# A decoder layer on eight cores: the last unit's value products, the order of the tail and its banks

## The chip, the cores and the metric

The kernel runs on the eight cores of one Trainium2 chip, one launch. Its time is the device time in microseconds of the slowest core. Each core has TensorE (PE, with its weight loads as PEld), VectorE (DVE), ScalarE (ACT), GpSimd (POOL) and SyncE (SP), and the queues run side by side; semaphores tie them together.

## The reference

A pre-norm decoder layer on x of 4 x 512 x 128 and a context of 4 x 77 x 128, all float32.

```python
x = x + attn(layernorm(x))                    # 16 heads of 8, causal
x = x + xattn(ctx, ctx, layernorm(x))         # one head of 128 over 77 rows
x = x + ffn(layernorm(x))
# attn: scores = relu(q k^T) * R_hat(|i - j|), causal mask, softmax(scores / sqrt(8)), times v, Wo, bo
# R_hat = (1 + exp(v)) / (1 + exp(v - w * |i - j|)) for each head
# xattn: softmax(q k^T / sqrt(128)) v, Wo, bo
# ffn: x_attn = norm(x) attn_w^T + attn_b + x
#      out = gelu(gelu(x_attn w1[e] + b1[e]) w2[e] + b2[e]) next_w^T + next_b), the expert e by block of 128 rows
```

## The kernel before

Each core has one batch (a pair of cores shares it) and two blocks of 128 rows of its own, A and B; a flag tells which of the four blocks those are. The 16 heads are 4 row groups (r) of 4 (g). The first half of the work is eight units: units 0 to 3 hold the scores of block A and of a cross part (two times four tiles of 128 x 128), units 4 to 7 those of block B (four tiles of 128 x 384). For each unit PE makes the scores, VectorE multiplies with the gate and takes maxima (`gates`) and shifts (`shifts`), PE turns the shifted scores (`turn_unit`), ScalarE takes the exponential into `probT` (`prob`), PE multiplies with the values (`values`: the 9 columns of a head's values and a one are stationary, 128 columns of probabilities stream, four heads in four column groups), ScalarE copies the result out of the bank (`o_copy`), PE turns it (`turn_context`) and ScalarE saves it (`ctx_save`). The last unit (7) goes head by head: `last_gate`, `last_shift`, `turn_last`, `last_prob`, and `last_values`, which has the probabilities as stationary operand and streams 9 columns of values, so that the result comes out with rows on partitions (the natural form). `last_x` adds the cross part on PE.

Then the tail, for A (t = 0) and B (t = 1): context sum and division, turn, output product (`attn_out`), scores against 77 keys (`xscore`), softmax (`xmax`, `xprob`, `xrec`), its turn (`xprob_turn`), cross output (`xout`), statistics, two normalised forms of the sum (`fnorm`, `flat`), turn (`fnorm_turn`), attention product (`xattn`), four up products (`up`), gelu (`hidden`), the last product (`next_product`, with w2 and next_w multiplied beforehand and a bias row by `next_bias`), gelu (`act`) and addition (`y`). Every engine's order is written out by hand; `A_AT` says in which unit's loop body A's first tail stages stand, and `stage(name, t)` issues one of them on the engine that has it. `keep_warm(bank, n)` issues n products of the identity that nobody reads (L906). A float32 product shows as two passes on PE, a turn as one.

Lines that are named below: L704 the gates of units 4 to 6; L984 scores of B; L1075 and L1069 values; L1036 `last_values`; L1027 and L1029 `last_x`; L505 `last_prob`; L757 reciprocal of the context sum; L1097 `context_turn`; L1103 the first half of `attn_out`; L572 the copy of the Wo keys (`wo_keys`); L813 the logits of `xmax`; L393 and L397 the reciprocal roots on POOL; L829 `xout_add`; L840 B's `fnorm` on VectorE; L847 `fnorm_copy` and L851 `xattn_copy` on VectorE; L1138 `up`; L1145 `next_bias`; L1151 `next_product`; L855 `y`.

## Time and profile before

| | us |
|---|---|
| median of 3 runs (lowest, highest) | 69.67 (69.48, 71.72) |
| the profiled execution | 69.83 |
| its spans, shortest and longest core | 66.1 and 68.1 |
| busy on core 7: PE, PEld, DVE, ACT, POOL | 58.6, 47.7, 41.7, 35.7, 19.3 |

A span runs from the first to the last instruction of a core. Busy time of PE is modelled, since matmuls are pipelined. In the timeline, start and duration are in microseconds from the span's start, equal instructions that follow each other are merged (x6), and a bracket tells how long the engine stood idle before and what ended that. In the chain of work that ended last, each piece is named by what it was.

### The profile page before, as it was taken

The page shows a single profiled execution, that of the slowest core. Times are in us where ns is not written, and L with a number is a line of the kernel's source. Part 1 is how long each engine was busy: PE and PEld are TensorE (multiplying, and loading weights), DVE is VectorE, ACT ScalarE, POOL GpSimd, SP SyncE. Part 2 cuts the span into 40 slices and gives each one's busy share as a digit, 9 for nine tenths or more (in the row PEclk, how much of TensorE's full clock was granted, in tenths as well). Part 3 has the DMA queues.
Part 4 walks back from the last instruction along what each step waited for, and adds up shares of the span by engine and source line. Part 5 has one row for each costly group of instructions (what it writes and reads, how often), then busy time and mean ns, then how long its engine had stood idle before and what let it go on. Part 6 is the DMA issues. An engine that isn't in the chain of part 4 may idle for free.

```text
span 67.8 us, 1546 instructions; the slowest of 8 cores (66.1 to 68.1 us)
## 1 busy us (share of the span) xinstructions
PE 58.6 (86%) x552; PEld 47.7 (70%) x552; DVE 41.7 (62%) x178; ACT 35.7 (53%) x93; POOL 19.3 (28%) x44
## 2 busy tenths in 40 slices
PE   0996697588799999999999699999999999699940
PEld 0995584486575795868757369489988989488930
DVE  0068423999999495999999979616053554442030
ACT  0807987999363484664837514785032082160810
POOL 6719031970870028200550000130003057400000
PEclk9999999999999999999999999999985556999998
DMA  0699840989955998864000000000000000000011
GB/s 0 202 161 249 247 175 3 153 118 129 122 71 114 326 198 137 170 186 156 5 0 0 10 0 0 0 0 0 10 0 0 0 0 5 0 0 0 0 39 39
DMA packets 6347, 5.13 MB, mean 76 GB/s; under 512 B 450, under 2 KB 5954, under 8 KB 6340
## 3 DMA queue, kind: packets, MB, share of 16 engines
q1 hardware_dynamic: 6052, 4.83, 33.8%
q10 hardware_dynamic: 288, 0.21, 1.1%
q8 instruction: 4, 0.07, 0.4%
q14 instruction: 3, 0.02, 0.1%
HBM read 4.85 MB, written 0.19 MB: 74 GB/s over the span
## 4 chain that ended last, share of the span: by engine, by line
PE 69%; DVE 9%; ACT 7%; DMA 6%; issue 4%; ACTq 1%; DVEq 0%
PE bank L1003 11%; PE bank L906 7%; DMA small<-in_small 6%; PE bank L984 5%; DVE zbuf L692 5%; PE bank L1036 4%; PE bank L1069 3%; PE bank L979 3%; PE bank L1138 3%; PE bank L1151 3%; PE bank L1075 3%; ACT probT L498 3%; PE bank L960 3%; PE bank L1019 2%; ACT gate L439 2%
## 5 line engine op out<-in xcount | busy, mean ns | idle before, releaser
L906 PE MATMUL bank<-ident 128*128 128x128 f32 x56 | 12.1, 373 | 1.7 <-POOL ident L289 1.7
L906 PEld LDWEIGHTS bank<-ident 128*128 128x128 f32 x56 | 11.1, 286 | 1.8 <-POOL ident L289 1.7
L498 ACT ACTIVATE probT<-bank 128x512 f32<-128x512 f32 x17 | 10.0, 596 | 3.2 <-PE bank L1003 2.0
L1003 PE MATMUL bank<-ident,zbuf 128*128 128x128 f32 x68 | 9.9, 279 | 0.5 <-DVE zbuf L736 0.2
L1003 PEld LDWEIGHTS bank<-ident,zbuf 128*128 128x128 f32 x68 | 7.4, 141 | 2.4 <-issue 1.8
L704 DVE CUSTOM_DVE_ANT_0 zbuf<-bank,gate,m_xb 128x384 f32<-128x384 f32 x12 | 6.7, 613 | 0.8 <-PE bank L984 0.7
L692 DVE CUSTOM_DVE_ANT_0 zbuf<-bank,gate 128x128 f32<-128x128 f32 x28 | 6.2, 282 | 0.9 <-PE bank L979 0.9
L736 DVE SCALAR_TENSOR_TENSOR zbuf<-zbuf,m_ax 128x512 f32<-128x512 f32 x8 | 6.5, 851 | 0.1
L439 ACT ACTIVATE gate<-range_ax,neg_v,small 128x256 f32<-128x256 f32 x12 | 6.3, 594 | 0.0
L513 ACT COPY o_sb<-bank 128x256 f32<-128x256 f32 (+1 forms) x7 | 2.3, 328 | 6.3 <-PE bank L1069 3.4
L741 DVE TENSOR_SCALAR zbuf<-zbuf,m_b 128x384 f32<-128x384 f32 x12 | 4.8, 464 | 0.1
L424 ACT ACT_TABLE_LOAD x3 | 3.8, 1283 | 1.7 <-PEq L1300 1.7
L979 PE MATMUL bank<-kT,q_m 32*128 32x128 f32 x64 | 2.9, 294 | 1.8 <-DVE m_ax L692 1.3
L546 ACT ACTIVATE hid<-bank,side 128x128 f32<-128x128 f32 x8 | 2.3, 366 | 3.7 <-PE bank L1138 3.7
L979 PEld LDWEIGHTS bank<-kT,q_m 32*128 32x128 f32 x64 | 2.2, 185 | 2.5 <-issue 1.4
L984 PE MATMUL bank<-kT,q_m 32*128 32x384 f32 x32 | 3.7, 533 | 0.0
L393 POOL TENSOR_TENSOR t_rstd<-t_rstd,mhalf 128x1 f32<-128x1 f32 x2 | 1.1, 570 | 8.4 <-DVE t_rstd L776 8.4
L1036 PE MATMUL bank<-v_all,probT 128*128 128x9 f32 x24 | 3.1, 257 | 0.0
L1036 PEld LDWEIGHTS bank<-v_all,probT 128*128 128x128 f32 x24 | 2.9, 192 | 0.3 <-ACT probT L505 0.2
L1075 PEld LDWEIGHTS bank<-probT,v_all 128*9 128x9 f32 x72 | 1.6, 90 | 1.8 <-issue 1.1
L1075 PE MATMUL bank<-probT,v_all 128*9 128x128 f32 x72 | 2.7, 274 | 0.1
L360 POOL TENSOR_SCALAR m_xb<-m_ax,small 128x16 f32<-128x16 f32 x1 | 1.3, 1296 | 5.2 <-DVE m_ax L692 5.2
(187 smaller groups left out, 119.3 us busy)
## 6 DMA issues: line engine op xcount, KB each, us to landing
gate<-strip_scratch SPq DMA_DIRECT2D x8, 256.0 KB, 9.4
w2T<-in_w2T SPq DMA_DIRECT2D x1, 512.0 KB, 7.5
gate_near<-strip_scratch SPq DMA_DIRECT2D x1, 512.0 KB, 6.3
w<-in_w SPq DMA_DIRECT2D x1, 512.0 KB, 9.0
side<-in_side SPq DMA_DIRECT2D x1, 448.0 KB, 7.2
wproj<-in_proj SPq DMA_DIRECT2D x1, 192.0 KB, 4.0
side<-in_side SPq DMA_DIRECT2D x1, 174.0 KB, 4.6
res<-in_rows ACTq DMA_DIRECT2D x1, 128.0 KB, 3.3
```

Source lines behind the costliest of these rows:

```text
L439: nc.scalar.activation(gate[:, u, r, 0:2 * P], range_ax[:, :], ACT.Sigmoid, bias=neg_v[:, g:g + 1], scale=small[:, SM_W + g:SM_W + g + 1]) ...
L498: nc.scalar.activation(probT[:, u % 2, k * 512:(k + 1) * 512], bank_of_turn(n), ACT.Exp).then_inc(exped, 1)
L692: last = dve.tensor_tensor_reduce(zbuf[:, u % ZBUFS, z:z + P], bank[:, r, k * P:(k + 1) * P], weight[:, ::-1], 1.0, 0.0, ALU.mult, ALU.max ...
L704: last = dve.tensor_tensor_reduce(zbuf[:, u % ZBUFS, r * 3 * P:(r + 1) * 3 * P], bank[:, r, 0:3 * P], gate[:, i, r, P:4 * P][:, ::-1], 1.0 ...
L736: dve.scalar_tensor_tensor(out=z, in0=z, scalar=0.0, in1=top, op0=ALU.max, op1=ALU.subtract).then_inc(shifted, 1)
L741: dve.tensor_scalar(z, z, 0.0, m_b[:, r, u - G:u - G + 1], ALU.max, ALU.subtract).then_inc(shifted, 1)
L906: mm(bank[:, b, 0:P], ident[:, :], ident[:, :], start=True, stop=True)
L979: last = mm(bank[:, r, k * P:(k + 1) * P], q_m[rows_of[r], i, k * P:(k + 1) * P], kT[rows_of[r], k * P:(k + 1) * P], start=True, stop=True)
L984: last = mm(bank[:, r, 0:3 * P], q_m[rows_of[r], i, 2 * P:3 * P], kT[rows_of[r], P:4 * P], start=True, stop=True)
L1003: last = mm(bank_of_turn(n)[:, r * P:(r + 1) * P], zbuf[:, u % ZBUFS, at:at + P], ident[:, :], start=(r == 0), stop=(r == R - 1 and not di ...
L1036: last = mm(last_sum(r), probT[:, LAST % 2, at:at + P], v_all[:, k + 1, G * r + G - 1, :], start=(k == 0 and r == 0), stop=(k == 2 and r = ...
L1075: last = mm(bank[32 * r:32 * r + VW, O_BANK, 0:P], v_all[:, k + 1, G * r + i, :], probT[:, u % 2, k * 512 + r * P:k * 512 + (r + 1) * P], ...
```

## The change

For the last unit, the values of three heads go through column groups as those of the other units do (`first_values`), ScalarE copies them out (`last_o_copy`), PE turns them back into bank 0 (`turn_first`), and the fourth head stays in the natural form beside them; the cross part is added on VectorE in `context_sum`. The first turn of the last unit is put ahead of the values of unit 6, and its turn of the context behind the second. A's context turn stands behind scores and values of its loop body, A's output product and scores behind the unit's turns, and the Wo keys ahead of the third turn of unit 5. In the tail, A's probability turn comes behind B's context turn, A's normalised forms move from POOL to VectorE, the bias rows of the last products stand ahead of B's cross output, three of A's up products stand ahead of B's turn, and banks are given out anew. The warming products are 3, 1, 5, 2, 1 instead of 2, 1, 1, 5, 1, 3, 1, 1, and one more in unit 0.

```diff
-        A_AT = {"context": (5, "early"), "context_sum": (5, "late"), "context_turn": (6, "start"),
-                "context_copy": (6, "start"), "attn_out": (6, "early"), "xscore": (6, "mid")}
+        A_AT = {"context": (5, "early"), "context_sum": (5, "late"), "context_turn": (6, "early"),
+                "context_copy": (6, "early"), "attn_out": (6, "end"), "xscore": (6, "end")}
...
         B_BANK = {"context_turn": 4, "attn_out": 5, "xscore": 6, "xprob_turn": 4, "xout": 5,
-                  "fnorm_turn": 4, "xattn": 6, "next": 4}
+                  "fnorm_turn": 4, "xattn": 5, "next": 6}
...
+            if name == "next":
+                return bank[:, 0, :]
...
+        UP_BANK = ((1, 2, 3, TAIL_BANK), (1, 2, 3, 4))
...
             stage("xout_rstd", 0)
-            stage("fnorm", 0)
-            stage("flat", 0)
             stage("xout_rstd", 1)
...
+            def last_o_copy():
+
+                act.wait_ge(pv_done, UNITS)
+                nc.scalar.copy(o_sb[0:(R - 1) * 32, LAST % 2, 0:P], bank[0:(R - 1) * 32, O_BANK, 0:P]
+                               ).then_inc(o_copied, 1)
...
             for u in range(LAST):
-                for name in a_tail(u, "start"):
-                    stage(name, 0)
                 if u >= 1:
                     o_copy(u - 1)
+                for name in a_tail(u, "early"):
+                    stage(name, 0)
                 prob(u, 0)
...
                     ctx_save(u - 1)
+                if u == G + 1:
+                    wo_key_copy()
                 if not is_ax(u):
                     prob(u, 2)
...
-                if u == G + 1:
-                    wo_key_copy()
             stage("res1_copy", 0)
+            last_prob(0)
             o_copy(LAST - 1)
-            last_prob(0)
+            last_prob(1)
             ctx_save(LAST - 1)
-            last_prob(1)
             factors("b")
             last_prob(2)
             last_prob(3)
+            last_o_copy()
+            stage("xprob", 0)
             stage("context_copy", 1)
-            stage("xprob", 0)
             stage("xprob_copy", 0)
...
                 elif name == "context_sum":
-                    dve.wait_ge(pv_done, UNITS)
-                    got = bank[:, 0, 0:P].rearrange("p (r g w) -> p r g w", g=1, w=32)
-                    divide(1, slice(G - 1, G), got).then_inc(done[name][t], 1)
+                    dve.wait_ge(o_turned, UNITS)
+                    last = slice(G - 1, G)
+                    got = bank[:, 0, 0:P].rearrange("p (r g w) -> p r g w", g=1, w=32)[:, :, :, 0:VW]
+                    link(dve.tensor_tensor(ctx_all[:, 1, :, last, :], got, part_x[:, 1, :, last, :], ALU.add))
+                    divide(1, last, ctx_all[:, 1, :, last, :]).then_inc(done[name][t], 1)
...
             early_context()
+            stage("xmax", 0)
             stage("context_sum", 1)
-            stage("xmax", 0)
...
             stage("xprob_copy", 1)
+            stage("fnorm", 0)
+            stage("flat", 0)
             stage("xout_add", 1)
...
-            def last_x():
...
+            def first_values():
+
+                pe.wait_ge(exped, first_turn(LAST) + R - 1)
+                pe.wait_ge(o_copied, LAST)
+                for k in range(3):
+                    for r in range(R - 1):
+                        at = r * 3 * P + k * P
+                        last = mm(bank[32 * r:32 * r + VW, O_BANK, 0:P], v_all[:, k + 1, G * r + G - 1, :],
+                                  probT[:, LAST % 2, at:at + P], start=(k == 0), stop=(k == 2))
+                last.then_inc(pv_done, 1)
+
+            def last_values():
+
+                r = R - 1
+                pe.wait_ge(exped, first_turn(LAST) + R)
                 for k in range(3):
                     at = r * 3 * P + k * P
-                    last = mm(last_sum(r), probT[:, LAST % 2, at:at + P], v_all[:, k + 1, G * r + G - 1, :],
-                              start=(k == 0 and r == 0), stop=(k == 2 and r == R - 1))
-                if r == R - 1:
-                    last.then_inc(pv_done, 1)
+                    mm(last_sum(r), probT[:, LAST % 2, at:at + P], v_all[:, k + 1, G * r + G - 1, :],
+                       start=(k == 0), stop=False)
+
+            def turn_first():
+
+                pe.wait_ge(o_copied, UNITS)
+                rows = (R - 1) * 32
+                mm(bank[:, 0, 0:rows], o_sb[0:rows, LAST % 2, 0:P], ident[0:rows, 0:rows], start=False, stop=True,
+                   is_transpose=True).then_inc(o_turned, 1)
...
                 for c in chunks:
-                    if t == 1:
+                    if t == 1 and c < FC - 1:
                         pe.wait_ge(done["hidden"][0], c + 1)
-                    mm(bank[:, c, 0:P], w1[:, t * FF + c * P:t * FF + (c + 1) * P], xat[:, t, :],
+                    mm(bank[:, UP_BANK[t][c], 0:P], w1[:, t * FF + c * P:t * FF + (c + 1) * P], xat[:, t, :],
...
             for u in range(LAST):
-                for name in a_tail(u, "start"):
-                    stage(name, 0)
...
-                    keep_warm(5, 2)
+                    keep_warm(5, 3)
                 for name in a_tail(u, "early"):
                     stage(name, 0)
                 turn_unit(u, 0)
-                for name in a_tail(u, "mid"):
-                    stage(name, 0)
                 turn_unit(u, 1)
                 if u >= 1:
                     turn_context(u - 1)
+                if u == G + 1:
+                    wo_keys()
                 if not is_ax(u):
                     turn_unit(u, 2)
...
-                if u == G + 1:
-                    wo_keys()
-
+                for name in a_tail(u, "end"):
+                    stage(name, 0)
+
+            turn_last(0)
             values(LAST - 1)
-            turn_last(0)
+            turn_last(1)
             turn_context(LAST - 1)
-            turn_last(1)
-            last_values(0)
             turn_last(2)
             turn_last(3)
-            last_values(1)
-            last_values(2)
-            last_x()
-            last_values(3)
-            keep_warm(3, 2)
+            first_values()
+            last_values()
+            turn_first()
+            keep_warm(3, 3)
             stage("context_turn", 1)
+            stage("xprob_turn", 0)
             keep_warm(3, 1)
             stage("attn_out", 1)
             stage("xscore", 1)
-            stage("xprob_turn", 0)
-            keep_warm(3, 1)
             stage("xout", 0)
+            next_bias(0)
             keep_warm(3, 5)
             stage("xprob_turn", 1)
+            next_bias(1)
+            stage("xout", 1)
+            stage("fnorm_turn", 0)
+            keep_warm(3, 2)
+            stage("xattn", 0)
             keep_warm(3, 1)
-            stage("xout", 1)
-            keep_warm(3, 3)
-            stage("fnorm_turn", 0)
-            keep_warm(3, 1)
-            stage("xattn", 0)
-            up(0, (0, 1))
+            up(0, (0, 1, 2))
             stage("fnorm_turn", 1)
-            up(0, (2, 3))
-            next_bias(0)
+            up(0, (3,))
             stage("xattn", 1)
-            next_bias(1)
             next_product(0, (0, 1))
             up(1, (0, 1, 2, 3))
             next_product(0, (2, 3))
-            keep_warm(5, 1)
             next_product(1, (0, 1, 2, 3))
```

## Rows read from the trace of the kernel before

**Rows 1.** Spans and mean granted clock of each core.
```profile
core 0: 67.4 us, clock 1.000
...
core 3: 68.1 us, clock 0.950
core 4: 66.1 us, clock 1.000
```

**Rows 2.** Chain that ended last, core 1: start us, us, what.
```profile
47.55 1.22 PE bank L1036 x6
...
64.99 0.29 DVE y_out L855
```

**Rows 3.** Stretch view, core 1: us, busy PE PEld DVE ACT POOL, PEclk, DMA.
```profile
48.00:50.00 2.00, 2.00 (x10) 2.00 (x11) 0.84 (x4) 0.00 (x0) 0.00 (x0) 0.50 0.00 0
```

**Rows 4.** Chain that ended last, core 4.
```profile
46.88 1.29 PE bank L1036 x12
...
48.62 0.67 PE bank L1036 x6
...
60.00 0.41 PE bank L1145 x2
...
61.05 0.89 PE bank L1138 x8
61.94 0.45 PE bank L1151 x4
...
62.61 0.91 PE bank L1151 x8
...
63.85 0.29 DVE y_out L855
```

**Rows 5.** Timeline, core 4, 37 to 39: start, us, engine line operation, [idle before].
```profile
37.74 0.08 DVE L704 DVE_READ_ACCUMULATOR2_ANT m_b<- 128x1 f32 x1
...
38.37 0.33 PE L1097 MATMUL bank<-ident,cnorm 128*128 128x128 f32 x1 [0.62 <-ACT wo_key L572]
...
38.63 0.93 PE L984 MATMUL bank<-kT,q_m 32*128 32x384 f32 x8
```

**Rows 6.** Timeline, core 4, 39 to 44: values of units 5 and 6.
```profile
39.48 0.84 PE L1075 MATMUL bank<-probT,v_all 128*9 128x128 f32 x24
...
40.26 0.30 PEld L1103 LDWEIGHTS bank<-res_bo,ident 128*128 128x128 f32 x2 [0.22 <-issue]
...
43.01 0.34 PEld L1075 LDWEIGHTS bank<-probT,v_all 128*9 128x9 f32 x16 [0.39 <-ACT ctx_b L522]
...
43.70 0.12 PEld L1075 LDWEIGHTS bank<-probT,v_all 128*9 128x9 f32 x8 [0.34 <-ACT probT L498]
```

**Rows 7.** Timeline, core 4, 46 to 50: last exponentials, context sum, B's turn.
```profile
46.52 0.88 ACT L505 ACTIVATE probT<-bank 128x384 f32<-128x384 f32 x2 [0.69 <-PE bank L1021]
...
49.32 0.18 DVE L757 RECIPROCAL ctx_rec<-bank 128x4 f32<-128x4 f32 x1 [2.23 <-PE bank L1036]
...
49.79 0.33 PE L1097 MATMUL bank<-ident,cnorm 128*128 128x128 f32 x1
```

**Rows 8.** Timeline, core 4, 51 to 58: VectorE and POOL in the tail.
```profile
51.78 0.56 POOL L393 TENSOR_TENSOR t_rstd<-t_rstd,mhalf 128x1 f32<-128x1 f32 x1 [6.59 <-DVE t_rstd L776]
...
52.95 0.28 DVE L813 SCALAR_TENSOR_TENSOR xlogit<-bank,t_rstd,xkey 128x77 f32<-128x77 f32 x1
...
55.34 0.35 DVE L829 SCALAR_TENSOR_TENSOR res<-bank,xrec,res 128x128 f32<-128x128 f32 x1 [0.58 <-PE bank L1115]
...
56.57 0.72 POOL L397 TENSOR_TENSOR t_rstd<-t_rstd,mhalf 128x2 f32<-128x2 f32 x1 [0.26 <-DVE t_rstd L776]
...
57.52 0.34 DVE L840 TENSOR_SCALAR fnorm<-res,t_mv,t_rstd 128x128 f32<-128x128 f32 x1
```

**Rows 9.** Timeline, core 4, 58 to 61: B's copies on VectorE.
```profile
58.53 0.29 DVE L847 COPY fnormT<-bank 128x128 f32<-128x128 f32 x1 [0.42 <-PE bank L1118]
...
60.03 0.35 DVE L851 TENSOR_SCALAR xat<-bank,attn_c 128x128 f32<-128x128 f32 x1 [1.21 <-PE bank L1126]
```

More of the change, by code:

```diff
@@ L398, in stage @@
                                        ).then_inc(done[name][t], 1)
-                elif name == "fnorm":
-                    pool.wait_ge(done["xout_rstd"][t], 1)
-                    pool.tensor_scalar(fnorm[:, t, :], res2[:, t, :], t_mv[:, t, 1, 0:1], t_rstd[:, t, 1, 1:2],
-                                       ALU.subtract, ALU.mult).then_inc(done[name][t], 1)
-                elif name == "flat":
-                    pool.tensor_scalar(flat[:, t, :], res2[:, t, :], t_mv[:, t, 1, 0:1], t_rstd[:, t, 1, 0:1],
-                                       ALU.subtract, ALU.mult).then_inc(done[name][t], 1)
             merge_ax()
@@ L526, in stage @@
             def stage(name, t):
-                if name in ("context_copy", "fnorm_copy"):
+                if name == "context_copy" or (name == "fnorm_copy" and t == 0):
                     dst = {"context_copy": cnormT, "fnorm_copy": fnormT}[name]
@@ L545, in stage @@
                         act.wait_ge(done["up"][t], c + 1)
-                        nc.scalar.activation(hid[:, t, c * P:(c + 1) * P], bank[:, c, 0:P], ACT.Gelu,
+                        nc.scalar.activation(hid[:, t, c * P:(c + 1) * P], bank[:, UP_BANK[t][c], 0:P], ACT.Gelu,
                                              bias=col[f"b1{TILES[t]}{c}"]).then_inc(done[name][t], 1)
@@ L1022, in turn_last @@
                    ).then_inc(turned, 1)
-            def last_x():
-                pe.wait_ge(x_scaled, 1)
-                mm(bank[:, 0, 0:(R - 1) * 32].rearrange("p (r w) -> p r w", w=32)[:, :, 0:VW], ident[:, :],
-                   part_x[:, 1, 0:R - 1, G - 1, :], start=False, stop=False)
-                mm(last_sum(R - 1), ident[:, :], part_x[:, 1, R - 1, G - 1, :], start=False, stop=False)
-            def last_values(r):
-                pe.wait_ge(exped, first_turn(LAST) + r + 1)
+            def first_values():
[10 more added lines that the diff above has]
+                pe.wait_ge(exped, first_turn(LAST) + R)
                 for k in range(3):
                     at = r * 3 * P + k * P
-                    last = mm(last_sum(r), probT[:, LAST % 2, at:at + P], v_all[:, k + 1, G * r + G - 1, :],
-                              start=(k == 0 and r == 0), stop=(k == 2 and r == R - 1))
-                if r == R - 1:
-                    last.then_inc(pv_done, 1)
+                    mm(last_sum(r), probT[:, LAST % 2, at:at + P], v_all[:, k + 1, G * r + G - 1, :],
[5 more added lines that the diff above has]
+                   is_transpose=True).then_inc(o_turned, 1)
             def centered_keys():
@@ L1143, in next_bias @@
                 if t == 0:
-                    pe.wait_ge(done["xattn_copy"][t], 1)
+                    pe.wait_ge(done["context_sum"][1], 1)
+                else:
+                    pe.wait_ge(done["xmax"][t], 1)
                 mm(tail_out("next", t)[:, 0:D], tile_sel[:, t * P:(t + 1) * P], out_b[:, :], start=True, stop=False)
```

## The prediction

> **What bounds the kernel now.** I read the list of cores first. The profiled execution took 69.83 us, its longest span is 68.1 us (core 3), so 1.73 us lie around the span. Its median stands at 69.67, so this execution is a fair one to reckon with. The cores differ for two reasons. Their inputs land at different times, and on some TensorE (PE) is granted less than full clock: core 3 has a mean of 0.950 in its 68.1 us, while cores 0 and 4 have 1.000 in 67.4 and 66.1 us [rows 1]. Core 0 is thus the last of the cores that keep the clock, and without a loss of clock it would set the time.
>
> What a loss costs is read from the chain that ended last, from the start of the last natural value product (L1036) to the last output addition (L855): 63.85 - 48.62 = 15.23 us on core 4 [rows 4], 64.99 - 47.55 = 17.44 us on core 1 [rows 2], 2.21 us more for the same work. The stretch view of core 1 shows why: 48 to 50 us is granted 0.50, which is 1.2 of 2.4 GHz [rows 3]. What PE did before it fell was the last unit's natural products, each of which loads 128 columns of probabilities and streams 9.
>
> Then the timeline of core 4, which keeps the clock throughout, so its durations hold for core 0 too. In its last 26 us the chain is PE's queue, in program order, with short waits where PE stands behind a copy. Those waits and the order of PE's queue are what the change touches, and I go through them in time order.
>
> **Part by part.** *Wo keys and A's turn.* Before, PE stands until the copy of the Wo keys and starts the turn of A's context at 38.37 and the scores of the last unit at 38.63 (L984). The last thing the scores need is the gate of unit 6, whose last maximum is read from 37.74 to 37.82 [rows 5]. After, product and copy sit ahead of the third turn of unit 5 in their queues (PE, ScalarE), where PE waits for an exponential anyway, and A's turn comes behind the scores. The scores start about 0.1 after the gates: 37.92 instead of 38.63, 0.7 gained. The turn's 0.1 moves behind them, where PE waits later on.
>
> *Unit 6.* A's Wo and score products now come after the unit's three turns. Before, PE's loads stood 0.39 and 0.34 us ahead of the values of unit 6 (for a saved context, then an exponential) [rows 6]. After, those products fill that place, but the third turn comes up earlier and waits for the exponential of the first. The sum of waits was 0.73; after it is between nothing and the same, so the gain is 0 to 0.73. I take 0.35, since the trace has no turn in that place.
>
> *Values of the last unit.* Removed: three heads of six natural passes, 3 x 0.65 (half of the 1.29 that twelve take), and the products that add the cross part, between 46.88 + 1.29 = 48.17 and 48.62, so 0.45 [rows 4]. Together 2.40 us of PE. Added: nine products in three column groups. The 24 passes of a unit in four groups take 0.77 (39.48, and the next matmul of another line starts at 40.26; the row's 0.84 includes the end of the pipeline) [rows 6]. They are six rounds; 18 passes in three groups are six rounds too, so 0.77. The bounds are 0.77 and, if groups did not overlap, 18 x 0.108 = 1.94. PE reaches them before the third head's exponential is done. Two exponentials take 0.88, 0.44 each [rows 7]; the wait is between 0 and 0.88, and by the order of turns and exponentials I estimate 0.12 + 0.36 for the two waits on the way. The turn of the context of unit 6 moves behind the second turn and waits for its copy, which now comes behind an exponential: 0.2 (estimate, half of one). The copy of the three heads out of the bank (ScalarE) is covered by the natural head (0.67). The turn back costs 0.11 plus 0.06 more until VectorE sees it. VectorE's new addition is 36 elements wide, between 0.18 (reciprocal, 4 wide [rows 7]) and 0.28 (L813, 77 wide [rows 8]): 0.24. Net: 2.40 - (0.77 + 0.48 + 0.20 + 0.17 + 0.24) = 0.54.
>
> The start of B's context turn, 49.79 before [rows 7], thus comes 0.7 + 0.35 + 0.54 = 1.6 earlier. The score maximum of A now runs ahead of the last context sum on VectorE; it costs nothing while the factors of B are done early, and about 0.5 if not. The larger block of warming products (three) ends inside VectorE's sum.
>
> The Trainium skill, TensorEngine Tiling, section Key Properties, says that a change of tiling mode drains the engine. The trace agrees at the end of a value group (a part of the 0.77 [rows 6]). By the rule the entry into the groups would drain as well, another 0.2, and the forecast would read 65.2; PE stands there for an exponential in any case.
>
> *B's scores.* A's probability turn now comes right behind B's context turn, so A's cross output no longer waits for B's products and VectorE is free when B's first reciprocal root is. That root ends at 51.78 + 0.56 = 52.34, but the logits of B (L813) start at 52.95, behind A's addition and statistics [rows 8]. After, they start at about 52.40 in this scale: 0.55.
>
> *A's normalised rows.* They leave POOL for VectorE (0.34 for one, L840). VectorE stood 0.58 ahead of B's addition (L829) [rows 8], and two such operations a quarter apart take 0.59, so B loses between 0 and 0.59; I take 0, since that idle time is the place where they are put. What hides them is the wait for B's cross output. A's branch then comes sooner, which the sum does not price by itself, and its copy no longer stands before B's normalisation: B's root ends at 56.57 + 0.72 = 57.29 and L840 starts at 57.52 [rows 8], so 0.18 gained.
>
> *PE in the feed-forward part.* B's turn stood behind two of A's up products, and the copy of it starts at 58.53 although L840 started at 57.52: 1.01 [rows 8, 9]. Without anything ahead it is 0.34 (L840) plus about 0.36 for one turn through PE and the way to VectorE (estimate: the 0.33 of the turn L1097 [rows 7], rounded up), 0.70, so 0.31 gained. Then the attention product stood behind two up products and a bias product: copy at 58.53, next step (L851) at 60.03, so 1.50 [rows 9]. Without them it is 0.29 for the copy and about 0.47 for the product of two passes with its end (estimate: L1097's 0.33 for one pass and 0.11 for the second, rounded up), 0.76, a gain of 0.74. The two bias products (0.41 each, L1145 [rows 4]) go to places where PE waits for a softmax. From L851 at 60.03 to L855 at 63.85 it is 3.82 now. After, the first half of A's last product fits into the wait, and what is left is 0.35 (L851) + 0.1 + 0.89 + 0.45 + 0.91 and 0.33 from the end of the last product to L855: 3.03 [rows 4, 9]. Gain 0.79. The new banks cost nothing; they take away a wait.
>
> From B's turn to the end: 0.55 + 0.18 + 0.31 + 0.74 + 0.79 = 2.57. All together 1.6 + 2.57 = 4.17. The third warming product in unit 0 is hidden by VectorE's first gates, and costs 0.2 if it is not.
>
> **The sum.** Core 0: 67.4 - 4.17 = 63.2, and 1.73 around it: **65.0 us**. Without the uncertain 0.35 and with the 0.59 lost it is 65.9; with the whole 0.73 and no waits in the value part (0.48 less) 64.1.
>
> **Rivals.**
> *The clock still falls on a late core.* Cores 1 and 3 show that it can fall [rows 1, 3], and the new tail has 12 warming products for 15. For it: the last natural head stays. Against it: 18 of 24 natural passes go, and the rest of the tail ran at full clock on core 0. If core 3 keeps what it loses now, 68.1 - 4.17 + 1.73 = 65.7; if core 0 gets core 1's 2.21, 65.0 + 2.2 = 67.2. The Trainium skill, TensorE: Matmul & The Clock Gate, Part 4, says that transposes do not count as a busy PE in the same way; by that rule the new turn-back and the turns before it make this case likelier. The trace speaks half against it, as core 4 keeps 1.000 through units that consist largely of turns [rows 1].
>
> *VectorE or the groups give part back.* The cross maximum ahead of the sum costs up to 0.5 from the point where B's factors come 0.4 later than I reckon, or the groups do not overlap (1.94 for 0.77, 1.2): 65.5 to 66.2. Against the second: four groups do overlap in this trace [rows 6].
>
> *No faster.* PE stays at 1.2 GHz from the groups to the end. From the groups to L855 it is about 14 us in the new order (46.88 to 63.85 before [rows 4], less 0.54 and 2.57), and about half of its chain is PE's passes (estimate); doubled, that is 6 to 7 us more, about 71. It decides from 3.4 us more on, half of that. Against it: the dearest loss here is 2.21 [rows 2, 4].
>
> *The change does not do what it says:* the scores of the last unit wait for something else than the Wo keys. The gates row [rows 5] allows 0.7 at most, and without it the time is 65.7.
>
> **How the numbers follow.** Forecast 0.55 (64.1 to 65.9), clock 0.25 (65.7 to 67.2), part given back 0.12, scores not freed 0.04, no faster 0.04. The range of 64.1 to 67.2 us leaves out the last case and a little of the others. About 2% can be told from no change here, so faster means under 68.3: all but the last case and a part of the worst mixtures. Faster 0.91, same 0.06, slower 0.03.
>
> **What would show it.** Scores of the last unit start right behind the gates of unit 6; the column-group products take 0.77 and 128-column passes stand where the natural ones were; B's logits start right after POOL's root; B's normalisation starts right after POOL's second root and its turn goes through PE at once; nothing but products stands between B's L851 and the end; granted clock 1.00 on all cores. It is wrong if a new wait for ScalarE stands ahead of the groups longer than 0.4 us, if the clock falls again, or if B's addition starts later behind A's normalised rows.

## The result and the profile after

The changed kernel takes 64.78 us (median of 4 runs, 64.67 to 65.03) beside 69.96 for the kernel before in the same comparison; the ratio is 0.9286, 95% interval 0.9211 to 0.9361. The profiled execution took 65.03 us, its longest span is 63.3 (core 0), so again 1.73 lie around it. Core 0's span was 67.4 before [rows 1].

The list of cores of the changed kernel:

```profile
core 0: 63.3 us, clock 1.000
...
core 6: 61.6 us, clock 0.998
```

No core loses clock in the tail. The stretch view of core 0 (us, busy PE, PEld, DVE, ACT, POOL, PEclk, DMA share, GB/s) has 1.00 from 48 us to the end, where core 1 had 0.50 before [rows 3]:

```profile
48.00:62.00 14.00, 12.13 (x89) 10.46 (x88) 6.91 (x30) 6.12 (x20) 1.96 (x3) 1.00 0.02 5
```

Core 0 has the longest span because it starts its scores last, at 12.56 us (core 1 at 10.46). A table of inputs lands there 0.89 later than on core 1 (5.73 against 4.84), and two early passes of 128 columns take 0.42 (10.03 to 10.45) where they take 0.22 on core 1 (8.19 to 8.41). That is half the rate, although the list gives core 0 a mean of 1.000. The same holds for core 0 before (0.43, first scores at 12.66), so the two executions can be compared; but the mean of 1.000 in [rows 1] does not show that core 0 worked at half rate ahead of its scores.

The timeline of core 0 after (start, us, engine line operation, [idle before and what ended it]); the new lines are L707 gates, L991 scores of B, L1010 and L1026 turns (with L1028 as the last product of a turn of the last unit), L1092 values of units 4 to 6, L1038 `first_values`, L1048 `last_values`, L1055 `turn_first`, L808 the addition, L1114 `context_turn`, L399 and L403 roots, L818 logits, L845 `fnorm`, L1135 its turn, L852 and L856 the two copies, L1155 `up`, L1170 `next_product`, L860 `y`:

```profile
38.90 0.08 DVE L707 DVE_READ_ACCUMULATOR2_ANT m_b<- 128x1 f32 x1
...
39.04 0.93 PE L991 MATMUL bank<-kT,q_m 32*128 32x384 f32 x8 [0.31 <-DVE m_b L707]
...
42.12 0.42 PEld L1010 LDWEIGHTS bank<-ident,zbuf 128*128 128x128 f32 x4 [0.38 <-ACT probT L494]
...
44.15 0.84 PE L1092 MATMUL bank<-probT,v_all 128*9 128x128 f32 x24
...
46.11 0.31 PEld L1026 LDWEIGHTS bank<-ident,zbuf 128*128 128x128 f32 x3 [0.24 <-ACT probT L501]
...
46.49 0.22 PE L1028 MATMUL bank<-causal_b,ident_b 128*128 128x128 bf16 x1
...
46.68 0.55 PEld L1038 LDWEIGHTS bank<-probT,v_all 128*9 128x9 f32 x18 [0.20 <-ACT probT L501]
46.68 0.83 PE L1038 MATMUL bank<-probT,v_all 128*9 128x128 f32 x18
47.45 0.84 PE L1048 MATMUL bank<-v_all,probT 128*128 128x9 f32 x6
...
48.14 0.28 PE L1055 MATMUL bank<-ident,o_sb 96*128 96x96 f32 x1
...
48.46 0.20 DVE L808 TENSOR_TENSOR ctx_all<-bank,part_x 128x36 f32<-128x36 f32 x1 [0.47 <-PE bank L1055]
48.69 0.18 DVE L760 RECIPROCAL ctx_rec<-ctx_all 128x4 f32<-128x4 f32 x1
...
49.15 0.33 PE L1114 MATMUL bank<-ident,cnorm 128*128 128x128 f32 x1
...
51.15 0.56 POOL L399 TENSOR_TENSOR t_rstd<-t_rstd,mhalf 128x1 f32<-128x1 f32 x1 [5.61 <-DVE t_rstd L779]
...
51.74 0.30 DVE L818 SCALAR_TENSOR_TENSOR xlogit<-bank,t_rstd,xkey 128x77 f32<-128x77 f32 x1
...
55.38 0.70 POOL L403 TENSOR_TENSOR t_rstd<-t_rstd,mhalf 128x2 f32<-128x2 f32 x1 [1.96 <-DVE t_rstd L779]
...
56.11 0.35 DVE L845 TENSOR_SCALAR fnorm<-res,t_mv,t_rstd 128x128 f32<-128x128 f32 x1 [0.36 <-POOL t_rstd L403]
...
56.59 0.27 PE L1135 MATMUL bank<-ident,fnorm 128*128 128x128 f32 x1
...
56.90 0.29 DVE L852 COPY fnormT<-bank 128x128 f32<-128x128 f32 x1 [0.19 <-PE bank L1135]
...
57.77 0.35 DVE L856 TENSOR_SCALAR xat<-bank,attn_c 128x128 f32<-128x128 f32 x1 [0.58 <-PE bank L1143]
...
58.22 1.13 PE L1155 MATMUL bank<-xat,w 128*128 128x128 f32 x8
...
61.04 0.29 DVE L860 TENSOR_TENSOR y_out<-act_out,res 128x128 f32<-128x128 f32 x1 [0.60 <-ACT act_out L552]
```

The scores start 0.06 behind the end of the last gate's read (38.98), B's logits 0.03 behind the end of the first root (51.71), B's normalisation 0.03 behind the second (56.08). Cut into the steps of the prediction, core 4 before beside core 0 after (the whole stretch takes 26.03 on all three cores that kept the clock in it before, 0, 4 and 5, and 22.05 or 22.06 on all eight after, so different cores can stand beside each other):

| step | before | after | gained | predicted |
|---|---|---|---|---|
| a: last gate read to scores of the last unit | 0.81 | 0.06 | 0.75 | 0.70 |
| b: scores to the end of the last unit's second turn | 6.57 | 6.49 | 0.08 | 0.35 |
| c: on to B's context turn | 4.59 | 3.62 | 0.97 | 0.54 |
| d: on to B's logits | 3.16 | 2.59 | 0.57 | 0.55 |
| e: on to B's `fnorm` | 4.57 | 4.37 | 0.20 | 0.18 |
| f: on to its copy | 1.01 | 0.79 | 0.22 | 0.31 |
| g: on to the attention copy | 1.50 | 0.87 | 0.63 | 0.74 |
| h: on to the last addition | 3.82 | 3.27 | 0.55 | 0.79 |
| together | 26.03 | 22.06 | 3.97 | 4.17 |

The profiled executions differ by 69.83 - 65.03 = 4.80: about 4.0 is this order, 0.1 an earlier start of core 0's first scores (12.66 before, 12.56 after), and 0.7 is core 3's 68.1 against core 0's 67.4 [rows 1], the loss of clock in the tail that is gone (1.10 in core 3's stretch, which started 0.37 earlier).

### The profile page after: what moved, and what is told of

It reads as the page before. It is cut to its first block, busy times and chain, and to the rows that moved or that the text cites. A ratio compares the mean times of both kernels' runs of the same rounds, so it can differ in the third digit from the quotient of the medians.

```text
span 63.3 us, 1535 instructions; the slowest of 8 cores (61.2 to 63.3 us)
## 1 busy us (share of the span) xinstructions
PE 55.0 (87%) x545; PEld 44.0 (69%) x545; DVE 41.9 (66%) x181; ACT 36.0 (57%) x94; POOL 17.8 (28%) x42
## 4 chain that ended last, share of the span: by engine, by line
PE 51%; DVE 29%; DMA 7%; issue 5%; ACT 2%; POOL 1%; ACTq 1%; DVEq 0%
DVE zbuf L707 10%; DMA small<-in_small 7%; DVE zbuf L744 5%; DVE zbuf L695 5%; PE bank L1010 5%; PE bank L1155 4%; PE bank L986 3%; PE bank L913 3%; PE bank L991 3%; PE bank L1170 3%; PE bank L1026 3%; PE bank L1092 2%; PE bank L925 2%; DVE zbuf L739 2%; PE bank L918 2%
## 5 line engine op out<-in xcount | busy, mean ns | idle before, releaser
L913 PE MATMUL bank<-ident 128*128 128x128 f32 x52 | 9.8, 344 | 1.7 <-POOL ident L295 1.7
L913 PEld LDWEIGHTS bank<-ident 128*128 128x128 f32 x52 | 8.7, 251 | 1.9 <-POOL ident L295 1.7
L1010 PE MATMUL bank<-ident,zbuf 128*128 128x128 f32 x68 | 9.7, 279 | 0.2
L1010 PEld LDWEIGHTS bank<-ident,zbuf 128*128 128x128 f32 x68 | 7.3, 141 | 2.1 <-issue 1.3
L707 DVE CUSTOM_DVE_ANT_0 zbuf<-bank,gate,m_xb 128x384 f32<-128x384 f32 x12 | 6.7, 613 | 0.8 <-PE bank L991 0.7
L739 DVE SCALAR_TENSOR_TENSOR zbuf<-zbuf,m_ax 128x512 f32<-128x512 f32 x8 | 6.0, 791 | 0.1
L991 PE MATMUL bank<-kT,q_m 32*128 32x384 f32 x32 | 3.7, 533 | 0.3 <-DVE m_b L707 0.3
L399 POOL TENSOR_TENSOR t_rstd<-t_rstd,mhalf 128x1 f32<-128x1 f32 x2 | 1.1, 570 | 6.9 <-DVE t_rstd L779 6.9
L334 POOL TENSOR_SCALAR_AFFINE_SELECT gate<-gate 128x512 f32<-128x512 f32 x3 | 2.1, 706 | 2.7 <-ACT gate L435 2.7
L342 POOL TENSOR_SCALAR q_m<-q_all,mask_c 128x384 f32<-128x384 f32 x3 | 1.7, 586 | 3.4 <-ACT q_all L455 3.4
L639 DVE BATCH_NORM_STATS2 stats<-res 128x6 f32<-128x128 f32 x4 | 0.9, 276 | 2.6 <-DMA res<-in_rows 2.6
L1014 PE MATMUL bank<-causal_b,ident_b 128*128 128x512 bf16 x7 | 2.7, 379 | 0.0
```

Of the source, the lines that this page charges most:

```text
L707: last = dve.tensor_tensor_reduce(zbuf[:, u % ZBUFS, r * 3 * P:(r + 1) * 3 * P], bank[:, r, 0:3 * P], gate[:, i, r, P:4 * P][:, ::-1], 1.0 ...
L739: dve.scalar_tensor_tensor(out=z, in0=z, scalar=0.0, in1=top, op0=ALU.max, op1=ALU.subtract).then_inc(shifted, 1)
L913: mm(bank[:, b, 0:P], ident[:, :], ident[:, :], start=True, stop=True)
L991: last = mm(bank[:, r, 0:3 * P], q_m[rows_of[r], i, 2 * P:3 * P], kT[rows_of[r], P:4 * P], start=True, stop=True)
L1010: last = mm(bank_of_turn(n)[:, r * P:(r + 1) * P], zbuf[:, u % ZBUFS, at:at + P], ident[:, :], start=(r == 0), stop=(r == R - 1 and not di ...
L1014: last = mm(bank_of_turn(n).rearrange("p (r n) -> p r n", n=P), ident_b[:, :], causal_b[:, :].rearrange("p (o n) -> p o n", o=1).to_broadc ...
```

## The experiments

Spans differ between cores by when their scores start. So I use the length from a core's first scores to its last addition, called the path, and of each run the shortest path among its cores. On cores that kept the clock behind the first 14 us it was 52.46 to 53.14 before (shortest on core 0: 12.66 to 65.12) and 48.47 after (seven cores: 48.47 to 48.56; core 2: 49.38). The cores with a longer path at full clock lose it ahead of the last gate of unit 6: on core 2 after, VectorE stands idle for 1.28 ahead of a gate at 22.76. From the end of the last gate's read to the last addition, the stretch of the table, all cores of a run that keep the clock agree within 0.03; I call it the tail stretch and give it where it decides.

**The changed kernel once more**, unaltered, bounds the scatter.

> The changed kernel once more, beside the others on the same chip: 64.8, 48.5 us from first scores to last addition on nearly all cores, mean clock 0.97 or more on each.

Path 48.48 (six cores 48.48 to 48.56, two 49.38 and 49.39), tail stretch 22.05 or 22.06 on all eight, median 65.04 (0.9332 of before, 0.9224 to 0.944). Its core 0 has a mean clock of 0.971, from a stretch that lies ahead of all this, with the inputs on their way:

```profile
8.00:12.00 4.00, 3.75 (x14) 3.17 (x14) 0.77 (x2) 2.46 (x6) 0.65 (x1) 0.57 0.38 128
...
48.00:62.00 14.00, 12.00 (x88) 10.33 (x87) 6.91 (x30) 6.02 (x20) 1.96 (x3) 1.00 0.02 5
```

That core's path is 48.49. The early loss lies ahead of the path: it belongs to the late first scores (12.42, 10.30 to 11.01 on the other seven cores) and so to the span, and a core's mean clock alone does not say whether the tail lost any.

**Back to the natural form.** Only the last unit's values are undone.

```diff
...
+            last_values(0)
...
-            first_values()
-            last_values()
-            turn_first()
+            last_values(1)
+            last_values(2)
+            last_x()
+            last_values(3)
...
```

> The changed kernel with the last unit's values in the natural form again (all four heads, cross part on PE), the rest as changed. Order theory: PE's own work comes back, so the stretch from the end of the second turn of the last unit to B's context turn grows from 3.6 us to about 4.6 on every core at full clock, and the time is about 65.8. Clock theory: the natural passes are what the granted clock falls after, so besides that 1.0 some of the eight cores show a mean clock under 0.98 and spans 1 to 2 us longer than the others; the time is 66.5 to 68.

The path is 49.38 (core 7) on cores that keep the clock, 0.91 longer. The profiled execution took 67.17, the least of six (median 70.11, highest 74.87; they scatter so widely that I read the path and the cores). Its list of cores:

```profile
core 0: 62.1 us, clock 1.000
core 1: 63.9 us, clock 0.973
core 2: 65.0 us, clock 0.974
...
core 6: 65.4 us, clock 0.948
```

and core 6 in stretches:

```profile
48.00:50.00 2.00, 2.00 (x17) 2.00 (x18) 0.45 (x3) 0.29 (x2) 0.00 (x0) 0.85 0.03 8
50.00:52.00 2.00, 2.00 (x11) 2.00 (x11) 0.00 (x0) 0.48 (x2) 0.00 (x0) 0.50 0.00 0
```

PE and its loads show 2.00 of 2.00 us busy, and the clock falls to 1.2 GHz all the same, behind the natural products. The tail stretch is 24.35 to 24.40 on cores 1, 2 and 6 and 22.96 to 22.98 on the other five, so a fall costs 1.4 here, and 1.10 to 2.20 on the five cores that fell before (the paths of the three are 50.91, 52.05 and 50.96; what they have beyond the 1.4 lies ahead of the stretch). So the groups do two things: 0.91 us of order, and they keep the clock. The theory of order alone gave too little for this run.

**The groups alone,** put into the kernel before.

```diff
...
-            last_values(0)
...
-            last_values(1)
-            last_values(2)
-            last_x()
-            last_values(3)
+            first_values()
+            last_values()
+            turn_first()
...
```

> The kernel before with the column groups alone (three heads in groups, copy, turn back, addition on VectorE), the order of everything else as before. Order theory: 1.0 us less on each core, clock as before, 68.8. Clock theory: all cores show a mean clock of 0.99 or more, so the last core is one that only starts late: 67.4 - 1.0 + 1.7 = 68.1. If the groups only helped because of the other moves, no change (69.7).

Path 51.53, 0.93 less than before (tail stretch 25.09 to 25.11 on all eight, 26.03 before), and 68.31 us (67.82 to 68.95) beside 70.08. All eight cores have 1.00 from 14 to 60 us; in the profile of before five of them fell below 1.00 in 48 to 54 (0.50 to 0.72). The gain of the whole, 1.8, is more than the path's 0.93, as the clock theory had it.

**Natural form with full-width products between.** The natural form again, with nine warming products spread over it.

```diff
...
+            last_values(0)
...
-            first_values()
-            last_values()
-            turn_first()
+            keep_warm(3, 3)
+            last_values(1)
+            keep_warm(3, 3)
+            last_values(2)
+            last_x()
+            keep_warm(3, 3)
+            last_values(3)
...
```

> The changed kernel with all four heads in the natural form, and three warming products of 128 streamed columns ahead of each of the last three heads: 9 products, 1.9 us of PE more than the natural form alone. If the clock falls because too few columns are streamed in that stretch, it holds now on nearly all cores: 49.4 + 1.9 = 51.3 us on a core, 67.6, with little spread. If the natural passes themselves bring it down, cores fall as with the natural form alone (three of eight in its profiled execution), 68 to 71.

67.69 us (0.97 of before, 0.9585 to 0.9814), path 51.40. The clock stays at 1.00 on all eight cores in the whole stretch; core 2:

```profile
48.00:52.00 4.00, 4.00 (x38) 4.00 (x38) 0.45 (x3) 0.18 (x2) 0.00 (x0) 1.00 0.00 0
```

PE was as busy as in the run that fell; what differed is that 128-column products stood between those of 9 columns. They cost 2.02 of path (51.40 - 49.38), more than the 1.4 of a fall in that run. The groups keep the clock without this cost.

**Without the tail's warming products.** The blocks 3, 1, 5, 2, 1 are dropped.

```diff
-            keep_warm(3, 3)
...
-            keep_warm(3, 1)
...
-            keep_warm(3, 5)
...
-            keep_warm(3, 2)
...
-            keep_warm(3, 1)
...
```

> The changed kernel without the twelve warming products of the tail. Order theory: they stand in waits and cost nothing, the clock stays as the real work holds it: 64.8, same. Clock theory: with three fifths of PE's passes left in places the clock falls on several cores in the tail and stays low for some us: 66 to 68.

67.96 us (66.8 to 69.11), 3.2 more for less work; paths 50.85 to 53.13, tail stretch 24.23 to 25.31. All eight cores fall. Core 0:

```profile
48.00:50.00 2.00, 2.00 (x10) 1.72 (x10) 1.04 (x5) 0.32 (x2) 0.56 (x1) 0.64 0.03 8
50.00:54.00 4.00, 2.46 (x9) 1.43 (x7) 2.58 (x13) 2.20 (x5) 0.70 (x1) 0.50 0.01 2
```

The groups do not keep the clock by themselves; the twelve warming products of the changed kernel's tail do their part. The Trainium skill, TensorE: Matmul & The Clock Gate, Part 4, says that transposes do not count as a busy PE in the same way. No run here settles that: the units consist largely of turns and run at 1.00, but always with other products between.

**Wo keys back** behind unit 5's third turn, A's turn left behind the scores.

```diff
...
-                if u == G + 1:
-                    wo_keys()
                 if not is_ax(u):
                     turn_unit(u, 2)
...
+                if u == G + 1:
+                    wo_keys()
...
```

> The changed kernel with the Wo keys' product and copy back behind the third turn of unit 5; A's context turn stays behind the scores. My prediction gave 0.7 us to the two moves together. Theory: putting the turn behind the scores alone frees the scores, since nothing ahead of them waits for the copy any more: 64.8 to 65.0, the scores of the last unit still within 0.2 us of the last gate of unit 6. Rival: the Wo keys' move is what frees them: scores 0.5 to 0.8 us later, 65.5.

64.93 us, path 48.48: no difference. In its timeline (core 4) the copy of the keys ends behind the start of the scores, and nothing waits for it:

```profile
39.04 0.93 PE L991 MATMUL bank<-kT,q_m 32*128 32x384 f32 x8
...
39.26 0.22 ACT L574 COPY wo_key<-bank 128x77 f32<-128x77 f32 x1
```

**Wo keys and A's turn back.** The same, with A's turn ahead of the scores again.

```diff
-        A_AT = {"context": (5, "early"), "context_sum": (5, "late"), "context_turn": (6, "early"),
-                "context_copy": (6, "early"), "attn_out": (6, "end"), "xscore": (6, "end")}
+        A_AT = {"context": (5, "early"), "context_sum": (5, "late"), "context_turn": (6, "start"),
+                "context_copy": (6, "start"), "attn_out": (6, "end"), "xscore": (6, "end")}
...
```

> The changed kernel with both moves taken back: Wo keys behind the third turn of unit 5 and A's context turn and its copy ahead of the scores of the last unit. If freeing the scores is worth what my prediction said, the scores start 0.7 to 0.8 us after the last gate of unit 6 again and a core at full clock takes about 49.2 us from its first scores to its last addition, where the changed kernel takes 48.5: 65.5. Rival: PE has slack in unit 6 and the last unit, which swallows it: 48.5 and 64.9.

65.67 us (0.9389 of before, 0.9262 to 0.9516), path 49.12, 0.65 more. The wait of [rows 5] is back (core 0; A's turn is L1116 in this kernel):

```profile
39.18 0.33 PE L1116 MATMUL bank<-ident,cnorm 128*128 128x128 f32 x1 [0.62 <-ACT wo_key L574]
```

With A's turn behind the scores, the place of the keys is worth nothing. The keys moved alone, with the turn ahead, were not run.

**A's output product in unit 6's idle place.** The changed kernel, with `attn_out` of A ahead of that unit's third turn and not behind it.

```diff
-                "context_copy": (6, "early"), "attn_out": (6, "end"), "xscore": (6, "end")}
+                "context_copy": (6, "early"), "attn_out": (6, "mid"), "xscore": (6, "end")}
...
+                for name in a_tail(u, "mid"):
+                    stage(name, 0)
                 if not is_ax(u):
                     turn_unit(u, 2)
```

> The changed kernel with A's output product (its half with the residual and the one with Wo) ahead of the third turn of unit 6 instead of behind it, where PE waits 0.38 us for the first exponential of that unit. Theory: it fills the wait, which was what my 0.35 us for unit 6 missed; the third turn starts 0.1 later, what follows about 0.3 earlier: 48.2 us on a core at full clock and 64.5. Rival: ScalarE sets the pace there (three exponentials and two copies in a row), then nothing moves: 48.5 and 64.8.

64.47 us (0.9167, 0.9018 to 0.9316), path 48.10: 0.37 less than the changed kernel. On core 6 the loads of the third turn have no idle time ahead of them:

```profile
41.98 0.39 PE L1122 MATMUL bank<-side,cnormT 128*128 128x128 f32 x2
42.10 0.47 PEld L1010 LDWEIGHTS bank<-ident,zbuf 128*128 128x128 f32 x4
```

**A's probability turn and logits back** behind B's scores (with one more warming product), behind the last context sum, and on ScalarE behind B's context copy.

```diff
+            stage("context_copy", 1)
             stage("xprob", 0)
-            stage("context_copy", 1)
...
+            stage("context_sum", 1)
             stage("xmax", 0)
-            stage("context_sum", 1)
...
             stage("context_turn", 1)
-            stage("xprob_turn", 0)
             keep_warm(3, 1)
             stage("attn_out", 1)
             stage("xscore", 1)
+            stage("xprob_turn", 0)
+            keep_warm(3, 1)
```

> The changed kernel with A's softmax at its old place: its maximum behind the last context sum on VectorE, its exponential behind B's context copy on ScalarE, its turn behind B's products on PE. My prediction gave this move 0.55 us (B's logits right behind POOL's root instead of behind A's addition). Theory: 0.5 to 0.6 more, 49.0 us from first scores to last addition on a core at full clock, 65.4. Rival: B's path waits for something else there too: 48.5 and 64.9.

65.65 us (0.9414, 0.9335 to 0.9492), path 49.02, 0.55 more. On core 5 VectorE takes A's addition (L834) first and the logits 1.17 behind the start of the root (0.59 in the changed kernel):

```profile
49.35 0.56 POOL L399 TENSOR_TENSOR t_rstd<-t_rstd,mhalf 128x1 f32<-128x1 f32 x1 [5.61 <-DVE t_rstd L779]
...
49.93 0.35 DVE L834 SCALAR_TENSOR_TENSOR res<-bank,xrec,res 128x128 f32<-128x128 f32 x1 [0.65 <-PE bank L1132]
...
50.52 0.28 DVE L818 SCALAR_TENSOR_TENSOR xlogit<-bank,t_rstd,xkey 128x77 f32<-128x77 f32 x1
```

**A's normalised forms back on POOL.**

```diff
...
+            stage("fnorm", 0)
+            stage("flat", 0)
             stage("xout_rstd", 1)
...
-            stage("fnorm", 0)
-            stage("flat", 0)
             stage("xout_add", 1)
```

> The changed kernel with A's two normalised forms back on POOL. My prediction said that B's path sets the end and gave the move only the 0.18 us of A's copy that stood ahead of B's normalisation. With PE's order as changed, A's three up products now stand ahead of B's turn, and on POOL A comes 0.8 to 0.9 later: they would end behind B's normalised rows and hold B's turn by about 0.5. Theory: 0.5 to 0.7 more, 65.4. Rival (as the sum had it): 0.2 or nothing, 64.9.

65.78 us (0.9447, 0.9344 to 0.955), path 0.54 to 0.7 longer. Core 1 (its lines lie a few further down: L855 `fnorm`, L1163 `up`, L1143 the turn, L862 its copy):

```profile
54.08 0.34 DVE L855 TENSOR_SCALAR fnorm<-res,t_mv,t_rstd 128x128 f32<-128x128 f32 x1
54.26 0.91 PE L1163 MATMUL bank<-xat,w 128*128 128x128 f32 x6 [0.27 <-issue]
...
55.01 0.27 PE L1143 MATMUL bank<-ident,fnorm 128*128 128x128 f32 x1
...
55.32 0.29 DVE L862 COPY fnormT<-bank 128x128 f32<-128x128 f32 x1 [0.64 <-PE bank L1143]
```

A's branch comes later, so its three up products start behind B's `fnorm`, and B's turn stands behind them: 1.24 from `fnorm` to its copy, 0.79 in the changed kernel. The forms on VectorE are thus what lets the new order of up products work.

**Bias rows back** among the feed-forward products.

```diff
-                    pe.wait_ge(done["context_sum"][1], 1)
+                    pe.wait_ge(done["xattn_copy"][0], 1)
...
-            next_bias(0)
...
-            next_bias(1)
...
             up(0, (3,))
+            next_bias(0)
             stage("xattn", 1)
+            next_bias(1)
             next_product(0, (0, 1))
```

> The changed kernel with the two bias rows of the last products at their old places (behind A's up products, and behind B's attention product), in the new banks. Theory: 0.41 us of PE each stand on B's path, less what waits hide: 0.2 before B's attention product and 0.15 after, together 0.3 to 0.4, 65.1 to 65.2, and 48.8 to 48.9 us from first scores to last addition on a core at full clock. Rival: nothing, since PE waits for VectorE there anyway.

65.68 us (0.9409, 0.9353 to 0.9466), path 49.20, 0.73 more: double what I expected. On core 2:

```profile
56.77 0.29 DVE L852 COPY fnormT<-bank 128x128 f32<-128x128 f32 x1 [0.19 <-PE bank L1135]
56.89 0.48 PE L1164 MATMUL bank<-out_b,row_sb 2*128 2x128 f32 x2
...
57.95 0.48 PE L1164 MATMUL bank<-out_b,row_sb 2*128 2x128 f32 x2
58.05 0.35 DVE L856 TENSOR_SCALAR xat<-bank,attn_c 128x128 f32<-128x128 f32 x1 [0.99 <-PE bank L1143]
...
58.91 1.06 PE L1155 MATMUL bank<-xat,w 128*128 128x128 f32 x8
```

From copy to attention copy it is 1.28 (0.87 in the changed kernel), from there to B's up products 0.86 (0.45): 0.41 each time, one bias row in full. I had thought that the second would hide behind the copy; PE had A's last product to do there, and that moved back by as much.

**A whole last product ahead of B's up.** The kernel with `attn_out` in the idle place, and all four chunks of A's last product ahead.

```diff
...
-            next_product(0, (0, 1))
+            next_product(0, (0, 1, 2, 3))
             up(1, (0, 1, 2, 3))
-            next_product(0, (2, 3))
```

> The version with A's output product ahead of the third turn of unit 6, and besides all of A's last product ahead of B's up products, where PE waits for VectorE's copy of B. Theory: B's up products start 0.15 later, but 0.43 of PE behind them goes: ScalarE's last gelu then sets the end, 0.2 less than 48.1, so 47.9 us from first scores to last addition and 64.2. Rival: the 0.15 is all that shows, 48.25.

64.28 us (0.9193, 0.897 to 0.9415), path 47.97. This is 0.5 of path under the changed kernel, and by the path the best version here; its median is 0.76 under that of the changed kernel beside it (65.04), though the intervals of the two ratios overlap. Of the 0.5, 0.13 came with this edit (48.10 - 47.97), and the chains that ended last show where from. The changed kernel, core 0:

```profile
57.73 0.45 PE bank L1170 x4
...
58.22 1.13 PE bank L1155 x8
59.35 1.35 PE bank L1170 x12
```

This one, core 3:

```profile
55.30 0.89 PE bank L1170 x8
56.19 0.89 PE bank L1155 x8
57.09 1.06 PE bank L1170 x8
```

The two sizes of the eight up products, 1.13 and 0.89, are two ways of counting: behind idle time the chain counts them from the start of the first, behind other products from the end of the product before. What is shorter is the end. The last up product ends 1.58 behind the start of the attention copy in the changed kernel (57.77 to 59.35) and 1.75 in this one (55.34 to 57.09), 0.17 later, as four more passes stand ahead; behind it PE needs 1.35 for twelve passes there and 1.06 for eight here, 0.29 less. From the attention copy to the last addition it is 3.14 (55.34 to 58.48), 3.27 in the changed kernel.

The moves undone one by one sum to 0.91 + 0.65 + 0.54 + 0.73 + 0.55 = 3.38 of the path's 3.99. The other 0.6 (order of the up products, a warming block that left the end, overlaps between moves) was not taken apart. The tail stretch gives the same within 0.02 for each of these runs.

## Why the prediction was right, and where it was not

The forecast of 65.0 met 64.78, on the chance of 0.91 for faster, and its mechanism (PE's queue in program order, with waits taken out of it) is what the runs show. The sum was 4.17 for a measured 3.97, but three of its eight terms were off by more than 0.2, in both directions. That the total came within 0.2 is in part luck: four terms were too small by 0.52 together (0.43 of it in c), four too large by 0.71. It is luck too that the last core of the profiled execution was again one that started late (12.56 for 12.66); the forecast took this start over from core 0 before.

One more line of core 4 before is needed below, the values of unit 6:

```profile
43.02 1.09 PE L1075 MATMUL bank<-probT,v_all 128*9 128x128 f32 x24
```

- **Wo keys and A's turn (a): size right, 0.70 for 0.75.** The rival that the scores wait for something else fell. The prediction named both moves as one step; the runs show that A's turn behind the scores is enough, and that the keys' new place adds nothing to it.
- **Unit 6 (b): mis-sized, 0.35 for 0.08.** The prediction read the waits of PE's loads ahead of the values, 0.73 [rows 6], as PE's own. They held PE for only 0.35: the third turn with its mask product took 0.83 before (42.19 to 43.02) and 0.71 after (42.12 to 42.83), the values 1.01 before (43.02 to 44.03) and 0.78 after (44.15 to 44.93). This 0.35 was gained, but the new wait at the third turn took nearly all of it: PE's loads wait 0.38 there for the first exponential, and the turn starts 0.42 behind the product ahead of it (41.70 to 42.12), 0.11 before (42.08 to 42.19). A's turn of 0.11 moved into this stretch and unit 6's own left it. That the products moved behind the turns were the filling that this place lost is shown by 0.37 that came back with `attn_out` in it.
- **Last unit's values (c): mis-sized, 0.54 for 0.97.** The groups took 0.77 (46.68 to 47.45), as priced. The waits were the error: 0.12 + 0.36 + 0.20 = 0.68 was charged. Counted from end to end, the stretch from the end of the second turn to the end of the fourth took 1.18 (45.53 to 46.71), where it was 1.68 before with a natural head of 0.65 in it, so it grew by 0.15, of which 0.11 is the context turn that moved in. The groups ended 0.03 and the last head 0.11 later than without a wait (48.29 - 47.51 = 0.78, for 0.67). That is 0.29 for 0.68: the exponentials were on the way while PE turned. The turn back added 0.13 (48.29 to 48.42) for 0.17, and the addition took 0.23 (48.46 to 48.69) for 0.24.
- **B's scores (d, e): right.** 0.57 for 0.55 and 0.20 for 0.18. A's forms on VectorE cost B's addition nothing that counts: from logits to addition 2.41, 2.39 before. The bound of 0.59 did not come about. But 0.18 is not what that move is worth in the new order, which holds B's turn back without it: undone, it costs 0.54.
- **Feed-forward (f, g, h): 1.40 for 1.84.** In f and g the way of a product from PE to VectorE was taken too short: `fnorm` ended at 56.46 and its copy started at 56.90, 0.44 for the estimated 0.36 (B's context turn, with PE idle ahead of it, took 0.42 from 49.10 to its copy at 49.52, so A's up products, right ahead of B's turn in the queue, held it by no more than 0.02); from the copy's end (57.19) to the next step 0.58 for 0.47. In h the eight up products took 1.13 for 0.89, and this 0.24 is the whole miss (3.27 for 3.03). The 0.89 came from a chain in which they follow other products [rows 4], so each counts 0.11; here PE stood idle ahead, and the first counts in full, as the 0.33 of the single pass L1114 does.
- **The clock rival did not come about,** and its reason against, that 18 of 24 natural passes go, fits the runs. They show more than the prediction had: without the groups three of eight cores fall, and without the tail's warming products all do.
- **Part given back:** the groups did overlap, and the maximum ahead of the sum cost nothing, as VectorE stood 0.47 ahead of the addition. The entry into the groups shows no time beyond the 0.20 that PE's loads waited for the exponential. By the rule of the Trainium skill (TensorEngine Tiling, Key Properties) that a change of tiling mode drains the engine, the prediction worked out 0.2 for it. Ahead of unit 6's values, where no exponential is waited for, the groups start 0.15 behind the start of the product before (44.00 to 44.15), and a turn behind the same kind of product starts 0.07 later (45.31 to 45.38): at most 0.08 for an entry. Whether as much lies within the 0.20 the trace cannot say.

## What to carry to other kernels

Cut the tail into steps from one engine's start to the next, and price each one as queue order plus the wait at its end: a product moved out of a queue also leaves the idle place that it filled, so look for what waits there next. Small products inside the last dependent chain cost their full time each, and belong where the engine waits for another. When a form of a product is chosen at the end of a chain, read the granted clock of all cores along with the passes, since a busy engine can still lose its clock. And compare a length whose start and end all cores share: here the tail stretch agreed within 0.03 where spans and paths differed by one or two us.

## What was not expected of the hardware

- PE at 2.00 of 2.00 us busy fell to 0.50 of its clock with products of 9 columns, and kept 1.00 with 128-column products among them.
- A bias product with two contraction rows took 0.41 for its two passes, about twice the 0.22 of two full ones in the same chains.
- Eight products counted 1.13 in the chain behind idle time of PE's loads of 0.21, and 0.89 right behind others, as the length of the first (0.33 alone, 0.11 in a row) counts only there.
- Two early passes took 0.42 on a core whose list gives a mean granted clock of 1.000, and 0.22 on the others.
